# One stacked matmul form for the scores of both query tiles, with on-chip copies of k, masks and q for both and no DMA for the rows of maxima

## The edit

Tile 0 takes the stacked form that only tile 1 had: `k_m` and `mask_m` hold four blocks of 64 queries instead of two, `q_m` holds both tiles, and the identity matmul with `mask_k` is gone. Copies are split by tile; those of tile 0 stand in the DMA queue behind one slab, those of tile 1 behind a second slab, and the other ten slabs behind all of them. `q_m`'s copy of tile 0 goes by chunk. ScalarE writes the row of maxima straight into `q_m` for both tiles (two activations of 1x512 per chunk), and the small row DMAs are gone; in return each `nm` waits for the copy of its chunk. The first spread of q goes through the banks of the maxima (`mxb`), with a zero-padded selector (`sel_wide`), and no longer through the banks in which k was spread. ScalarE computes `mask_s`, which GpSimd did. All five orders were laid out anew; PE's gains six `warmm` (128x512 matmuls whose result nobody reads) and the load of `Wo` moves behind the copies of k and masks.

```diff
 SP_ORDER = order("""
-    x wk c*2 wq cols sel masks wq wv wo slab*2 units kput mput*2 rows qput*2 slab*2 put slab put slab put slab
-    put slab*5 y*4
+    x wk c*2 wq cols sel masks wq units wv slab mput kput wo qput*4 slab rows units kput mput qput*2 slab*10 y*4
 """)
 PE_ORDER = order("""
-    warm*18 xT warm*8 xT warm*2 k q*2 spk q*2 warm spq warm*4 spq mxh*2 q*2 mxh*2 q mxh q spq mxh*2 mrow v mxh
-    spq mxh v mxh mrow mxh sc mxh sc mxh*2 mrow sc mxh sc mxh wt*2 mxg mrow wt*2 sc mxg sc denT mxg wt sc mrow
-    mxg sc wt mxg wt*2 mrow mxg sc denT sc mxg wt mrow wt attT mxg sc*2 attT sc out mrow out wt*2 sc*2 wt sc x2T
-    wt*3 denT gu attT gu denT out attT gu out gu*2 down x2T gu*7 down*5
+    warm*21 xT warm*8 xT k warm*2 q*2 spk q*2 spq q mxh*2 q spq q mxh*2 q spq mxh*2 mrow v mxh spq mxh v mxh*2
+    warmm*4 mxh warmm*2 mxh mrow mxh sc mxh sc mxh mrow mxh sc wt mxg mrow sc wt mxg sc*2 wt mxg mrow sc wt mxg
+    sc wt*2 mxg denT sc wt mrow wt mxg sc*2 denT mxg wt mrow sc wt mxg attT sc*2 wt*2 attT out*2 mrow wt*2 denT
+    sc*2 attT wt x2T wt out denT gu*2 attT gu out gu*2 down x2T gu*7 down*5
 """)
 ACT_ORDER = order("""
-    ld_ident warm wk ch xh ch wq xh wq gates kh pad_m mask_k qh spk wq qh wq spq_lo wv spq wo qh wo qh spq nm spq
-    nm exp*2 nm exp*2 nm un exp*3 nm exp un nm exp*2 nm ath exp ath exp*2 nm un exp*3 h2h un th ath th fh ath fh
+    ld_ident warm wk ch xh ch wq xh wq gates kh mask_s qh pad_m wq*2 spk spq_lo wv qh*2 spq qh spq*2 wo nm wo nm
+    exp nm exp*3 nm exp*2 un nm exp*3 nm un exp*2 nm exp ath exp*2 ath un nm exp ath exp h2h un th*2 fh ath th
...
 DVE_ORDER = order("""
-    stats1*2 ln1 wk cl ln1 xl cl wq columns xl wq gates kl mask_m spk ql*2 spq_hi mx*4 ql mx ql mx*4 v mx*11 atT
+    stats1*2 ln1 wk cl ln1 cl xl wq xl columns kl wq ql spk mask_m spq_hi ql mx*2 ql mx*2 ql mx*4 v mx*8 gates
...
 POOL_ORDER = order("""
-    power1*2 mask_q wql*2 wvl wo cast wo cast xb cast*5 power2 cast*5 power2 ya*2
+    power1*2 sel_wide mask_q wql*2 wvl cast wo*2 cast xb cast*6 power2 cast*4 power2 ya*2
 """)
+Q_PUTS = [(0, (m,)) for m in range(CHUNKS)] + [(1, (0, 1)), (1, (2, 3))]
...
                 if name == "kput":
-                    sp.wait_ge(spread_done, 2)
-                    sp.dma_start(k_m[low_rows, :, :, :].rearrange("p b g l -> p b (g l)"),
+                    sp.wait_ge(ks_done, 2)
+                    sp.dma_start(k_m[low_rows, 2 * n:2 * n + 2, :, :].rearrange("p b g l -> p b (g l)"),
...
                 if name == "qput":
-                    sp.wait_ge(spread_done, 2 * (CHUNKS + 1))
...
+                    t, chunks = Q_PUTS[n]
+                    sp.wait_ge(q0_done, 1)
+                    sp.wait_ge(spread_done, chunks[-1] + 1)
+                    pairs = slice(4 * chunks[0], 4 * chunks[-1] + 4)
+                    for b in range(2):
+                        sp.dma_start(q_m[low_rows, t, b, pairs, :],
+                                     qs[64 * b:64 * b + 64, t, pairs, :]).then_inc(q_put[n], 16)
...
-                if name == "put":
-                    sp.wait_ge(nm_done, CHUNKS + n + 1)
...
-                        sp.dma_start(q_m[MAX_ROW:MAX_ROW + 1, n, b, :, :], nm[4 * b:4 * b + 4, n, :]).then_inc(rows_put[n], 16)
...
                 if name == "nm":
                     t, m = divmod(n, CHUNKS)
                     act.wait_ge(mrow_ready, n + 1)
-                    if t == 0:
-                        for b in range(2):
-                            row = 64 * b + MAX_ROW
-                            last = act.activation(qs[row:row + 1, 0, 4 * m:4 * m + 4, :].rearrange("p i q -> p (i q)"), tpb[row:row + 1, :],
-                                                  ACT.Copy)
-                        last.then_inc(nm_done, 1)
-                    else:
-                        act.activation(nm[:, m, :], tpb[0:8, 0:P], ACT.Copy).then_inc(nm_done, 1)
+                    act.wait_ge(q_put[q_put_of(t, m)], 32)
+                    for b in range(2):
+                        row = 64 * b + MAX_ROW
+                        last = act.activation(q_m[MAX_ROW:MAX_ROW + 1, t, b, 4 * m:4 * m + 4, :].rearrange("p i q -> p (i q)"),
+                                              tpb[row:row + 1, :], ACT.Copy)
+                    last.then_inc(nm_done, 1)
...
                 if name == "spq":
...
                     for r in range(4):
                         for part, half in enumerate((qh, ql)):
+                            if n == 0:
+                                last = mm(mxb[:, r // 2, L * (r % 2):L * (r % 2 + 1)], sel_wide[:, r, part, :], half[:, n, :],
+                                          start=part == 0, stop=part == 1)
...
                 if name == "mrow":
-                    if t == 0:
-                        for i in range(4):
-                            for b in range(2):
-                                row, at = 64 * b + MAX_ROW, 4 * b + i
-                                last = mm(tpb[row:row + 1, tile(i)], mn[:, 0, m, at:at + 1], ident_b[:, :],
-                                          start=True, stop=True)
-                        last.then_inc(mrow_ready, 1)
-                    else:
-                        mm(tpb[0:8, 0:P], mn[:, 1, m, :], ident_b[:, :], start=True, stop=True).then_inc(mrow_ready, 1)
+                    for i in range(4):
+                        for b in range(2):
+                            row, at = 64 * b + MAX_ROW, 4 * b + i
+                            last = mm(tpb[row:row + 1, tile(i)], mn[:, t, m, at:at + 1], ident_b[:, :],
+                                      start=True, stop=True)
+                    last.then_inc(mrow_ready, 1)
                 if name == "sc":
...
+                    if g == 0:
+                        pe.wait_ge(k_put[t], 16)
+                        pe.wait_ge(units_put[t], 16)
+                        pe.wait_ge(mask_put[t], 32)
                     past(pe, exp_done, n - 1)
-                    if t == 0:
-                        for b in range(2):
-                            mm(quad[:, banks.start + b, :].rearrange("p (k i q) -> p k i q", k=2, i=2), ident_b[:, :],
-                               mask_k[:, :, :].rearrange("p k (o q) -> p k o q", o=1).broadcast_to([P, 2, 2, P]),
-                               start=True, stop=False)
-                        for kt in range(TT):
-                            for i in range(2):
-                                for b in range(2):
-                                    at = 2 * P * kt + P * i
-                                    last = mm(quad[:, banks.start + b, at:at + P],
-                                              ks[64 * b:64 * b + STACK, g, tile(kt)],
-                                              qs[64 * b:64 * b + STACK, 0, 2 * g + i, :],
-                                              start=False, stop=kt == 1 and i == 1)
...
+                    for kt in range(TT):
+                        for s in (2 * t, 2 * t + 1):
+                            block = slice(64 * (s % 2), 64 * (s % 2) + 64)
+                            at = quad[:, banks.start + kt, :].rearrange("p (b i q) -> p b i q", b=2, i=2)
+                            last = mm(at[:, :, :, block], k_m[:, s, g, tile(kt)],
+                                      q_m[:, t, :, 2 * g:2 * g + 2, block], start=True, stop=True)
                     last.then_inc(t_ready, 1)
```

More of the change, by code:

```diff
@@ L18 @@
 FU = FT // 2
+BLOCKS = L // 64
 SX = 4.0
@@ L76 @@
+    mx*9 atT mx*3 atT mx*4 atl*2 x2 stats2 atT ln2 atl h2l atT ga ff ga fl atl ff ga ff x2 fl*2 stats2 ga ff ln2
+    ga fl ff fl h2l ga ff ga ff fl ga ff fl ga fl ff ga fl ff ga fl ff ga fl ff y*2 fl y*2
 """)
 POOL_ORDER = order("""
-    power1*2 mask_q wql*2 wvl wo cast wo cast xb cast*5 power2 cast*5 power2 ya*2
+    power1*2 sel_wide mask_q wql*2 wvl cast wo*2 cast xb cast*6 power2 cast*4 power2 ya*2
 """)
 CAST_BY = {"Pool": tuple(range(12)), "DVE": (), "ACT": ()}
+Q_PUTS = [(0, (m,)) for m in range(CHUNKS)] + [(1, (0, 1)), (1, (2, 3))]
@@ L91, in three, with q_put_of @@
     return (w_h, d_h), (w_h, d_l), (w_l, d_h)
+def q_put_of(t, m):
+    return next(i for i, (tt, chunks) in enumerate(Q_PUTS) if tt == t and m in chunks)
 def past(eng, sem, count):
@@ L137, in xattn_ffn @@
         ident, ident_b = sb("ident", [P, P], f32), sb("ident_b", [P, P], bf16)
-        sel = sb("sel", [P, 3, 2, P], f16)
+        sel, sel_wide = sb("sel", [P, 3, 2, P], f16), sb("sel_wide", [P, 4, 2, P], f16)
         cols, rows = sb("cols", [P, COLS], f32), sb("rows", [P, 2, D], f32)
@@ L144, in xattn_ffn @@
         warm, warm_pe = sb("warm", [P, 1], f32), sb("warm_pe", [P, D], bf16)
-        masks_u8 = sb("masks_u8", [P, 5 * L + TT * P + 4], u8)
-        padc, mask_s = sb("padc", [P, TT], f32), sb("mask_s", [P, 1 + TT, L], f32)
-        mask_q, mask_k = sb("mask_q", [P, TT, L], f32), sb("mask_k", [P, TT, P], bf16)
+        masks_u8 = sb("masks_u8", [P, (TT + 1 + BLOCKS) * L], u8)
+        mask_s, mask_q = sb("mask_s", [P, 1 + TT, L], f32), sb("mask_q", [P, TT, L], f32)
```

(109 more changed lines are left out.)

44 lines of the change are left out of this document (10 added, 34 removed).

## The program it belongs to

```python
# per core: x [256, 512], ctx [256, 512]; H = 32 heads, G = 8 groups of k/v, 4 heads per group, head size 16
def xattn(X, ctx, mask, pad):
    q = X @ Wq.T + bq                  # 32 heads x 16
    k = ctx @ Wk.T + bk                # 8 groups x 16
    v = ctx @ Wv.T + bv
    scores = einsum('bgrqd,bgkd->bgrqk', q, k) / sqrt(16)
    scores = where(mask[q, k] | pad[k], -inf, scores)
    return softmax(scores, -1) @ v @ Wo.T + bo

def ffn(x):
    gate = silu((x @ fp8(gate_w)) * gate_scale)
    up = (x @ fp8(up_w)) * up_scale
    return ((gate * up) @ fp8(down_w)) * down_scale

x = x + tanh(g0) * xattn(layernorm(x), ctx, mask, pad)
x = x + tanh(g1) * ffn(layernorm(x))
```

## Baseline

| what | before |
|---|---|
| median of 2 runs | 105.92 us (105.92 to 105.92) |
| profiled execution, its own time | 104.2 us |
| span of the profiled core (core 3, the slowest; cores 98.6 to 102.2) | 102.2 us |
| TensorE matmul (PE) busy | 91.5 us, 90% |
| VectorE (DVE) busy | 65.0 us, 64% |
| ScalarE (ACT) busy | 54.4 us, 53% |
| GpSimd (POOL) busy | 41.1 us, 40% |
| PE busy in 32 to 40, 40 to 48, 48 to 56 us | 8.00, 7.78, 6.08 of 8.00 us |
| ACT busy in the same stretches | 7.32, 4.81, 4.22 of 8.00 us |
| DMA moved | 16.98 MB |

### Its profile

How to read it: one execution, slowest core, us unless ns; L and a number is a source line. 1 busy time by engine, 2 the same in 40 slices (tenths; PEclk the granted TensorE clock), 3 DMA queues, 4 the chain that set the end, 5 groups by cost and what they waited for, 6 DMA issues and landing times.

```text
span 102.2 us, 2869 instructions; the slowest of 8 cores (98.6 to 102.2 us)
## 1 busy us (share of the span) xinstructions
PE 91.5 (90%) x1153; PEld 62.4 (61%) x1153; DVE 65.0 (64%) x236; ACT 54.4 (53%) x103; POOL 41.1 (40%) x44
## 2 busy tenths in 40 slices
PE   4991999799999999999849999599999999999970
PEld 1331586265644655566424679577976999985850
DVE  0029999579998679779720623468975466868331
ACT  5004669996979895748563683244253246362000
POOL 4005009899999029850534505167640000000500
PEclk9999999999999999999999999999999999999998
DMA  0989999999999999108674099998000000000211
GB/s 19 251 223 270 280 324 320 329 313 198 212 205 191 176 190 360 71 3 293 245 215 176 5 301 283 272 310 361 30 0 0 0 6 0 0 6 0 93 61 51
DMA packets 6076, 16.98 MB, mean 166 GB/s; under 512 B 624, under 2 KB 3184, under 8 KB 5872
## 3 DMA queue, kind: packets, MB, share of 16 engines
q1 hardware_dynamic: 5920, 16.74, 58.5%
q10 hardware_dynamic: 144, 0.07, 0.5%
HBM read 14.70 MB, written 0.52 MB: 149 GB/s over the span
## 4 chain that ended last, share of the span: by engine, by line
PE 67%; DMA 14%; ACT 6%; SPq 4%; DVE 3%; issue 3%
PE mxb L865 14%; DMA masks_u<-in_masks 10%; PE quad L881 10%; PE quad L865 7%; PE avb L813 5%; PE quad L779 4%; PE mxb L732 4%; DMA q_m<-nm 3%; PE quad L838 3%; PE mxb L838 3%; PE quad L786 3%; PE quad L796 2%; PE mxb L740 2%; ACT ws L467 2%; PE tpb L820 2%
## 5 line engine op out<-in xcount | busy, mean ns | idle before, releaser
L571 DVE CUSTOM_DVE_ANT_0 junk<-mxb,mask_q 128x256 bf16<-128x256 f32 x64 | 23.4, 420 | 4.6 <-PE mxb L740 2.5
L467 ACT ACTIVATE ws<-quad 128x1024 f32<-128x1024 f32 x16 | 16.1, 1024 | 4.2 <-PE quad L796 2.0
L664 PE MATMUL mxb<-warm_pe 128*128 128x512 bf16 x33 | 10.2, 462 | 1.3 <-POOL warm_pe L331 1.3
L881 PE MATMUL quad<-wd,f_hl 128*128 128x256 fp8e4 (+1 forms) x72 | 10.7, 308 | 0.0
L491 ACT ACTIVATE th<-mxb,tanh_s 128x128 f32<-128x128 f32 x16 | 5.0, 364 | 10.3 <-PE mxb L865 10.3
L813 PE MATMUL avb<-ws,va 128*32 128x128 f32 x256 | 9.2, 276 | 0.1
L391 POOL TENSOR_TENSOR xin<-xin,xb 128x256 f32<-128x256 f32 x2 | 1.4, 724 | 19.3 <-DVE xin L642 19.3
L865 PE MATMUL mxb<-h_l,wg 128*128 128x128 f16 x64 | 8.0, 219 | 1.0 <-issue 1.0
L881 PEld LDWEIGHTS quad<-wd,f_hl 128*128 128x128 f16 x72 | 7.0, 98 | 3.1
L865 PE MATMUL mxb<-h_h,wg 128*128 128x128 f16 x64 | 8.1, 219 | 0.0
L865 PE MATMUL mxb<-h_l,wu 128*128 128x128 f16 x64 | 8.0, 219 | 0.0
(11 more groups left out here) (151 smaller groups left out, 218.3 us busy)
## 6 DMA issues: line engine op xcount, KB each, us to landing
st_f<-in_gate_w SPq DMA_DIRECT2D x3, 768.0 KB, 11.8
st_f<-in_up_w SPq DMA_DIRECT2D x3, 768.0 KB, 12.9
st_f<-in_down_w SPq DMA_DIRECT2D x2, 768.0 KB, 10.3
st_wq<-in_Wq_t SPq DMA_DIRECT2D x2, 512.0 KB, 9.9
st_wo<-in_Wo_t SPq DMA_DIRECT2D x1, 1024.0 KB, 12.8
st_wq<-in_gate_w SPq DMA_DIRECT2D x1, 768.0 KB, 5.6
st_wo<-in_up_w SPq DMA_DIRECT2D x1, 768.0 KB, 6.0
st_wq<-in_down_w SPq DMA_DIRECT2D x1, 768.0 KB, 12.9
```

The lines of the kernel that those rows point to most:

```text
L467: act.activation(ws[:, n % WS, :, :, :].rearrange("p b j q -> p b (j q)"), quad[:, score_banks(n), :], ACT.Exp, scale=1.0 / SSC).then_inc( ...
L571: last = dve.tensor_tensor_reduce(junk[:, n % 2, i, :], mxb[:, b, L * i:L * (i + 1)], mask_q[:, t, :], -1.0 / SM, 3.4e38, ALU.add, ALU.min ...
L664: mm(mxb[:, 0, :], warm_pe[:, 0:P], warm_pe[:, :], start=True, stop=True)
L881: last = mm(bank, d[:, c, tile(t)], wd8[:, c, part], start=c == 0 and s == 0, stop=c == FT - 1 and s == 1)
```

## A guess before measuring

TensorE was taken to bound the kernel from the first maxima on, ScalarE close behind; 4.3 us removed less work given back left 1.7 us, mostly eaten by a later first exponential: 105.0 us, between 102.5 and 108.3.

## Timing with the edit

The kernel now needs 7.9% more time.

The changed kernel takes 113.24 us (median of 11 runs, 112.46 to 113.72) against 105.16 us for the kernel before, run beside it (median of 10). The ratio is 1.079, with a 95% interval of 1.075 to 1.084: slower by 8%. In some executions the cores of one die show a lower granted clock and the time is longer; medians are over all runs, while ratios and their intervals compare only executions without that, so a ratio need not be the quotient of the medians. The profiled execution took 112.46 us and has a span of 110.5 us on its slowest core.

The account below looks back on a forecast made before the run.

Parts of the forecast that it names:

- TensorE works 1.7 us less: TensorE from the first maxima on: 4.3 us removed, less what is given back, leaves it near 1.7 us less.
- 2.5 us of score work saved: TensorE, scores of tile 0: the stacked form saves 0.31 us for each of eight groups, 2.5 us.
- 2.6 us given back to filler matmuls, longer transposes and the spread of q: TensorE's added work: six filler matmuls 1.3 us, longer tile-1 transposes of maxima 0.7, first spread of q about 0.6.
- The wait for the row DMA goes, 1.8 us: TensorE ahead of the tile-1 scores: its 1.8 us idle, waiting for rows of maxima by DMA, disappears.
- ScalarE can carry 3.7 us more: ScalarE, row writes of tile 1: 3.7 us more, absorbed only in about 4.2 us of idle before the exponentials.
- The first exponential comes 1 to 3 us later: ScalarE's start of the exponentials: 1 to 3 us later than the 30.3 us of before, eating most of the gain.
- The wait that was named: ScalarE, tile 0's first row write: it waits for its q copy, queued behind k, masks and Wo.
- The price of a copy: DMA queue: a k copy took 12.8 us from issue to landing, used to judge how late copies make ScalarE start.
- The way to the slow side that was named: q copy lands near 31 us, ScalarE runs full from there, FFN work starts 3 us late: 108.5 us.

## Review

### Why the prediction was wrong

The main cause: the change doubles the copies of k, masks, units and q (about 4 MB in all, 2 MB of them new). They go through the one DMA queue, those of k and masks for tile 0 ahead of Wo, and all of them ahead of ten of the twelve slabs (pieces of the FFN's weights). In the profiled execution of the changed kernel Wo was issued at 21.94 us instead of 6.96 and landed near 33.7 us; ScalarE stood 3.0 us for it, and 2.8 to 6.1 us on the eight cores. Tile 1's copy of q came near 50 us, and ScalarE stood 2.4 us for that (0.4 to 2.4 us on three cores, none on the others). With the copies not issued (constants stood in for what they bring) and Wo ahead of the slabs, the same engine orders took 105.41 us, 1.021 times the kernel before (1.007 to 1.035), where the changed kernel is at 1.079. With Wo ahead and the copies issued, but nothing held up by them, the ratio was still 1.078. So about six of the eight per cent are the queue's (four to eight by the intervals).

Point by point:

- **TensorE works 1.7 us less.** This net was made of 2.5 us of score work saved, 2.6 us given back to filler matmuls, longer transposes and the spread of q, and the 1.8 us wait of the next point. The busy part came out: a stacked group of tile 0 does cost what one of tile 1 did (four matmuls in about 0.6 us at full clock), and with the copies gone TensorE was busy 91.1 to 92.2 us on the eight cores, against 90.3 to 91.8 before. So the whole net gain hung on the wait. In the changed kernel TensorE was busy 93.5 to 96.9 us, with a part of it at the lower clock.
- **The wait for the row DMA goes, 1.8 us.** It went, but a wait on one engine isn't time gained. With this part alone put into the kernel before, TensorE waited 0.93 and 0.74 us for ScalarE's row writes in its place, and the time was 1.005 of before (0.998 to 1.011).
- **ScalarE can carry 3.7 us more.** Right: 4.0 us more in that run, no loss.
- **The first exponential comes 1 to 3 us later.** This step failed. It came 8.1 us later, at 38.38 instead of 30.28 us. The wait that was named, of the first row write for its copy of q, was not the one that held: ScalarE's order has half of Wo ahead of that row write, and ScalarE waited 3.0 us for Wo. The price of a copy was taken from its time from issue to landing, 12.8 us, but the issue itself was late: the queue waits in order, so Wo was issued behind a copy whose source was ready only at 19.4 us. With Wo loaded ahead, the first exponential came at 34.91 us. With the copies gone as well it came at 33.63, so 3.3 of the 8.1 us remain without any copy in the queue; that they belong to the new orders is argued, not shown.
- **The queue was counted once, at its first reader.** This is the larger miss. Tile 1's copies and the ten slabs behind them were not in the sum, and neither was a later reader of the queue. Loading Wo ahead brought the first exponential 3.5 us forward and the time stayed at 112.14 us, since the first row write of tile 1 then waited 5.12 us for q. With no copy waited for at all and Wo ahead, it stayed at 112.86, since the second layer norm stood behind the cast of the eighth slab (4.7 us on the slowest core). In the changed kernel itself this last wait was hidden behind the first two. The way to the slow side that was named, 108.5 us, has only the late q copy in it.
- **The clock.** No term stood for it. In the changed kernel the granted clock was 0.78 in 18 to 25 us and 0.79 in 48 to 56, with waits of 2.29 and 2.12 us in these stretches; with Wo late and the copies not waited for, a wait of 4.70 us was followed by eight busy microseconds at 0.56. With the copies gone it was 1.00 in every stretch. The Trainium skill ("TensorE: Matmul & The Clock Gate", what's actually happening) says that the default state is throttled and that activity releases it, with 1.2 and 2.4 GHz as the two states; the rows agree. No run here separates what the waits and what the slow clock cost, since in these stretches the clock was low only where a wait was.

What stays open: whether the bytes or their place in the queue count for more, as the copies were taken out together with their place, and a run with the copies behind the slabs was not made. Also open is the part of the new GpSimd order, which puts the power of the second layer norm behind the eighth slab's cast instead of the seventh: it was not put back alone. And so is the 2% that is left without copies. There the first exponential still comes at 33.63 us, 3.3 later than before, and TensorE still stands 1.6 us at 20.4 us for a low part of Wq from GpSimd, because the new order puts the third chunk of q ahead of the first maxima. That this makes the 2% is argued, not shown. The memsets that set that run's constants are not the reason: its first transposes start at 9.82 us, as in the kernel before. From the first exponential to the first FFN matmul it needs 31.7 us (before: 31.4), and from there to the end 37.2 us (before: 40.5), so in the profiled executions most of the 3.3 us comes back at the end.

### What to carry to other kernels

Price a DMA that is put into an in-order queue by everything that stands behind it, and by the time at which its own source is ready, not by its landing time alone: one piece that waits for a late source stops every load after it. List all readers of the queue down to the end of the kernel; where several stand in a row, freeing the first only uncovers the next. To tell the queue from the engines, take the transfers out, and not only the waits for them: without the waits the kernel stayed at 112.86 us, without the transfers it took 105.41. A wait of one engine that disappears is a gain only if the engine that replaces the transfer is not needed in the same place.

### What the runs showed of the hardware

A GpSimd operation took longer beside one of VectorE. From the timelines of VectorE and GpSimd of the kernel after:

```profile
18.18 1.22 DVE L578 SCALAR_TENSOR_TENSOR mask_m<-masks_u,pad_m 128x1024 f16<-128x1024 uint8 x1
...
18.21 1.67 POOL L340 TENSOR_SCALAR st_wq<-st_wq 128x512 f32<-128x512 f32 x1 [0.54 <-ACT f_hl L404]
...
21.20 0.62 POOL L340 TENSOR_SCALAR st_wq<-st_wq 128x512 f32<-128x512 f32 x1
```

The scaling of Wq took 1.67 us beside `mask_m`, which the change made twice as wide, and 0.62 us alone; TensorE's 2.29 us wait, until 21.16 us, is for the low part that follows it. In the run without copies GpSimd's next operation stood beside `mask_m`, and took 2.08 us instead of 1.15. The Trainium skill ("SBUF — State Buffer", two separate sides) says that VectorE and GpSimd share a pair of ports under an exclusive lock, held for a whole instruction, and counts among its holders a VectorE operation with two SBUF inputs, against a GpSimd operation that reads SBUF. The rows agree: `mask_m` reads two SBUF tiles, the scaling of Wq reads one, `mask_m` ends at 19.40 us, and GpSimd's operation ends about half a microsecond after it.
